# Wdd through x_sb in 16 KB runs, x by quads, generation by tile pairs, most stores behind Wdu

### Which function is being tuned?

```python
dWd = ((h_lang @ Wdd.T + bdd) * 0.1).reshape(B, 128, 512)   # Wdd: 65536 x 128, 33.5 MB
dWu = ((h_lang @ Wdu.T + bdu) * 0.1).reshape(B, 512, 128)   # Wdu: 65536 x 128, 33.5 MB
down = relu(einsum('bld,bnd->bln', x, Wd + dWd) + bd)
up = einsum('bln,bdn->bld', down, Wu + dWu) + bu
return x + up
```

### Which lines change?

The order in which the loads are issued, the sizes of the pieces and the order of TensorE's and VectorE's work are changed; the arithmetic is not. Wdd is loaded in 16 pieces of 2 MB (16 KB per partition) into the four half-quads of `x_sb` that x fills last; x comes in eight pieces of four batches and half of the width (16 KB per partition in a row); a generation is two tiles into a PSUM tile of two banks, which one transpose and one placing treat; two half down sums stand ahead of the last Wdd pair and two behind it; Wdu's ring serves Wdu alone, its first four tiles are issued among the x pieces; the stores of one quad of a chunk are 1 MB, and from the second one of chunk 1 on they wait for the last Wdu tile. Loops are written out. The diff shows the lines that are added and some that stay; what they replace stands in the listing above.

```diff
 BATCH, SEQ, DIM, NECK, COND = 16, 512, 512, 128, 128
 P = 128
 DCH = DIM // P
+CP = 2
+QUADS = 4
+QB = BATCH // QUADS
 QUAD = 32
 NQ = P // QUAD
 BANK = 512
 PER = BANK // QUAD
 TILE = NQ * BANK
 TILES = NECK * DIM // TILE
+PAIRS = TILES // 2
 CH_TILES = TILES // DCH
+CH_PAIRS = PAIRS // DCH
 RING = 4
+SLOTS = 4
 GEN_BANKS = 2
 MAIN_BANKS = 4
 DELTA_SCALE = 0.1
 def build(nc, wdd, wdu, bases, small, x, out):
     f32 = mybir.dt.float32
     ALU = mybir.AluOpType
     ACT = mybir.ActivationFunctionType
         def sem(name):
             return ctx.enter_context(nc.semaphore(name))
+        x_sb = sbuf("x_sb", [P, QUADS, DCH, QB, SEQ])
         neck = sbuf("neck", [P, BATCH, DCH * NECK])
         wu = sbuf("wu", [P, 2, BATCH, P])
         ring = sbuf("ring", [P, RING, TILE])
+        turned = sbuf("turned", [P, 2, 2 * BANK])
         base = sbuf("base", [P, DIM])
         small_sb = sbuf("small_sb", [P, QUAD + 1 + DCH])
         cond_t = small_sb[:, 0:QUAD]
         bd_col = small_sb[:, QUAD:QUAD + 1]
         BU = QUAD + 1
         raw = wu[:, 1].rearrange("p b n -> p (b n)").rearrange("p (k n) -> p k n", k=4)
+        gen_ps = [ctx.enter_context(nc.psum_tensor(f"gen_ps{n}", [P, 2 * BANK], f32)) for n in range(GEN_BANKS)]
         main_ps = [ctx.enter_context(nc.psum_tensor(f"main_ps{n}", [P, SEQ], f32)) for n in range(MAIN_BANKS)]
         bases_loaded = sem("bases_loaded")
         small_loaded = sem("small_loaded")
+        wdd_loaded = [sem(f"wdd_loaded{n}") for n in range(SLOTS)]
+        wdu_loaded = [sem(f"wdu_loaded{n}") for n in range(RING)]
+        x_loaded = [[sem(f"x_loaded{q}_{h}") for h in range(CP)] for q in range(QUADS)]
         base_made = sem("base_made")
         generated = sem("generated")
         gen_turned = sem("gen_turned")
         out_ready = sem("out_ready")
         out_stored = sem("out_stored")
+        def x_half(q, h):
+            return x_sb[:, q, CP * h:CP * h + CP, :, :].rearrange("p c b l -> p (c b l)")
+        def wdd_slot(s):
+            return x_half(2 + s // CP, s % CP)
+        def wdd_cols(s, h, j):
+            return x_sb[:, 2 + s // CP, CP * (s % CP) + h, j, :]
         block = ctx.enter_context(nc.Block())
         @block.sync
         def _(sp):
+            def load_x(q, h):
+                sp.dma_start(x_half(q, h), x[q, h]).then_inc(x_loaded[q][h], 16)
+            def load_wdu(t):
+                if t >= RING:
+                    sp.wait_ge(generated, TILES + t - RING + 1)
+                sp.dma_start(ring[:, t % RING, :], wdu[t]).then_inc(wdu_loaded[t % RING], 16)
+            for p in range(PAIRS):
+                if p >= SLOTS:
+                    sp.wait_ge(generated, 2 * (p - SLOTS) + 2)
+                sp.dma_start(wdd_slot(p % SLOTS), wdd[p]).then_inc(wdd_loaded[p % SLOTS], 16)
+                if p == PAIRS - 3:
+                    load_x(0, 0)
+            load_x(0, 1)
+            for h in range(CP):
+                load_x(1, h)
+            for s in range(SLOTS):
+                sp.wait_ge(generated, TILES - 2 * SLOTS + 2 * s + 2)
+                load_x(2 + s // CP, s % CP)
+                if s == 1:
+                    load_wdu(0)
+                    load_wdu(1)
+                if s == 2:
+                    load_wdu(2)
+                    load_wdu(3)
+            for t in range(RING, TILES):
+                load_wdu(t)
         @block.tensor
         def _(pe):
+            def refill(p):
+                if p >= GEN_BANKS:
+                    pe.wait_ge(gen_turned, p - GEN_BANKS + 1)
+            def gen_wdd(p):
+                refill(p)
+                pe.wait_ge(wdd_loaded[p % SLOTS], 16 * (p // SLOTS + 1))
+                for h in range(2):
+                    for j in range(NQ):
+                        last = nc.tensor.matmul(gen_ps[p % GEN_BANKS][QUAD * j:QUAD * j + QUAD, h * BANK:h * BANK + BANK],
+                                                cond_t, wdd_cols(p % SLOTS, h, j), start=True, stop=True)
+                    last.then_inc(generated, 1)
+            def gen_wdu(m):
+                refill(PAIRS + m)
+                for h in range(2):
+                    t = 2 * m + h
+                    pe.wait_ge(wdu_loaded[t % RING], 16 * (t // RING + 1))
+                    for j in range(NQ):
+                        last = nc.tensor.matmul(gen_ps[m % GEN_BANKS][QUAD * j:QUAD * j + QUAD, h * BANK:h * BANK + BANK],
+                                                cond_t, ring[:, t % RING, j * BANK:(j + 1) * BANK], start=True, stop=True)
+                    last.then_inc(generated, 1)
+            def down(b, h):
+                if h == 0 and b >= MAIN_BANKS:
+                    pe.wait_ge(relu_done, b - MAIN_BANKS + 1)
+                for c in range(CP * h, CP * h + CP):
+                    last = nc.tensor.matmul(main_ps[b % MAIN_BANKS][:, :], neck[:, b, c * NECK:(c + 1) * NECK],
+                                            x_sb[:, b // QB, c, b % QB, :], start=(c == 0), stop=(c == DCH - 1))
+                if h == CP - 1:
+                    last.then_inc(down_done, 1)
+            def up(c, b):
+                u = c * BATCH + b
+                if u < MAIN_BANKS:
+                    pe.wait_ge(relu_done, BATCH)
+                else:
+                    pe.wait_ge(out_ready, u - MAIN_BANKS + 1)
+                nc.tensor.matmul(main_ps[u % MAIN_BANKS][:, :], wu[:, c % 2, b, :],
+                                 neck[:, b, :], start=True, stop=True).then_inc(up_done, 1)
             pe.wait_ge(small_loaded, 16)
+            for p in range(PAIRS - 1):
+                gen_wdd(p)
+            pe.wait_ge(x_loaded[0][0], 16)
+            pe.wait_ge(weights_ready, PAIRS // 2)
+            down(0, 0)
+            down(1, 0)
+            gen_wdd(PAIRS - 1)
+            down(2, 0)
+            down(3, 0)
+            pe.wait_ge(weights_ready, PAIRS)
+            pe.wait_ge(x_loaded[0][1], 16)
+            for b in range(QB):
+                down(b, 1)
+            for h in range(CP):
+                pe.wait_ge(x_loaded[1][h], 16)
+                for b in range(QB, 2 * QB):
+                    down(b, h)
+            pe.wait_ge(x_loaded[2][0], 16)
+            for b in range(2 * QB, 3 * QB):
+                down(b, 0)
+            gen_wdu(0)
+            pe.wait_ge(x_loaded[2][1], 16)
+            for b in range(2 * QB, 3 * QB):
+                down(b, 1)
+            gen_wdu(1)
+            pe.wait_ge(x_loaded[3][0], 16)
+            for b in range(3 * QB, 4 * QB):
+                down(b, 0)
+            gen_wdu(2)
+            pe.wait_ge(x_loaded[3][1], 16)
+            down(12, 1)
+            down(13, 1)
+            gen_wdu(3)
+            down(14, 1)
+            down(15, 1)
             for c in range(DCH):
+                for k in range(CH_PAIRS):
                     if c < DCH - 1:
+                        gen_wdu((c + 1) * CH_PAIRS + k)
+                    if k == 0:
+                        pe.wait_ge(weights_ready, PAIRS + (c + 1) * CH_PAIRS)
+                    for b in range(k * QB, k * QB + QB):
+                        up(c, b)
         @block.vector
         def _(dve):
                     .then_inc(base_made, 1)
                 dve.wait_ge(base_made, which + 1)
+            def weights(p, dst, col):
+                dve.wait_ge(generated, 2 * p + 2)
+                nc.vector.transpose(turned[:, p % 2, :], gen_ps[p % GEN_BANKS][:, :]).then_inc(gen_turned, 1)
+                dve.wait_ge(gen_turned, p + 1)
+                delta = turned[:, p % 2, :].rearrange("p (q b) -> p b q", b=QUAD)[:, 0:BATCH, :]
                 nc.vector.scalar_tensor_tensor(out=dst, in0=delta, scalar=DELTA_SCALE,
+                                               in1=base[:, col:col + 2 * PER].unsqueeze(1)
+                                               .to_broadcast([P, BATCH, 2 * PER]),
                                                op0=ALU.mult, op1=ALU.add).then_inc(weights_ready, 1)
+            def neck_weights(p):
+                weights(p, neck[:, :, 2 * PER * p:2 * PER * p + 2 * PER], 2 * PER * p)
+            def up_weights(m):
+                col = 2 * PER * (m % CH_PAIRS)
+                weights(PAIRS + m, wu[:, (m // CH_PAIRS) % 2, :, col:col + 2 * PER], 2 * PER * m)
+            def add_x(c, b):
+                u = c * BATCH + b
+                dve.wait_ge(up_done, u + 1)
+                xo = x_sb[:, b // QB, c, b % QB, :]
+                nc.vector.scalar_tensor_tensor(out=xo, in0=main_ps[u % MAIN_BANKS][:, :],
+                                               scalar=small_sb[:, BU + c:BU + c + 1], in1=xo,
+                                               op0=ALU.add, op1=ALU.add).then_inc(out_ready, 1)
             dve.wait_ge(bases_loaded, 16)
             make_base(0)
+            for p in range(PAIRS):
+                neck_weights(p)
+            dve.wait_ge(weights_ready, PAIRS)
             make_base(1)
+            for m in range(CH_PAIRS):
+                up_weights(m)
```

(92 more changed lines are left out.)

12 lines of the change are left out of this document (removed).

### Where does the old version spend its time?

One profiled execution on the slowest core, in us unless ns is written; L12 is line 12 of the kernel. 1 busy time (PEld: TensorE's weight loads), 2 busy tenths in 40 slices (PEclk: granted clock), 3 DMA queues, 4 the chain that ended last, 5 costly groups with the idle time before them and its releaser, 6 DMA issues.

```text
span 263.4 us, 2523 instructions
## 1 busy us (share of the span) xinstructions
PE 206.4 (78%) x768; PEld 58.1 (22%) x768; DVE 129.0 (49%) x194; ACT 16.1 (6%) x20; POOL 0.2 (0%) x4
## 2 busy tenths in 40 slices
PE   0575666675842879999999997999778878877993
PEld 0000000000000033343333432222222222222441
DVE  0265645454550531012120123999757777667884
ACT  0000000000000004132142221000000000000000
POOL 0000000000000000000000000000000000000000
PEclk9997775766575559999999999999999999999999
DMA  6999999999999999999999843999999999996786
GB/s 257 427 424 419 425 422 422 419 424 423 422 408 427 410 415 412 415 415 410 413 414 417 358 163 124 379 403 394 419 429 424 430 424 427 425 429 272 308 355 253
DMA packets 16757, 101.81 MB, mean 386 GB/s; under 512 B 1648, under 2 KB 1648, under 8 KB 6896
## 3 DMA queue, kind: packets, MB, share of 16 engines
q1 hardware_dynamic: 13440, 83.89, 77.8%
q10 hardware_dynamic: 3312, 17.85, 16.5%
HBM read 84.95 MB, written 16.78 MB: 386 GB/s over the span
## 4 chain that ended last, share of the span: by engine, by line
DMA 48%; PE 47%; issue 2%; DVE 1%; SPq 1%; DVEq 0%
DMA ring<-wdd 27%; PE main_ps L152 22%; DMA ring<-wdu 21%; PE gen_ps L132 14%; PE main_ps L171 11%; DVE turned L185 1%; SPq L97 0%; DVE x_sb L225 0%; DVE neck L191 0%; SPq L102 0%; SPq L121 0%; DVEq L225 0%; DVEq L191 0%
## 5 line engine op out<-in xcount | busy, mean ns | idle before, releaser
L132 PE MATMUL gen_ps<-ring,small_sb 128*32 128x512 f32 x512 | 89.5, 779 | 51.2 <-DMA ring<-wdd 35.6
L185 DVE STREAM_TRANSPOSE turned<-gen_ps 128x512 f32<-128x512 f32 x64 | 45.9, 717 | 107.0 <-PE gen_ps L132 106.1
L171 PE MATMUL main_ps<-neck,wu 128*128 128x512 f32 x128 | 61.3, 612 | 0.0
L152 PE MATMUL main_ps<-x_sb,neck 128*128 128x512 f32 x128 | 59.1, 616 | 1.6 <-DVE neck L191 1.6
L225 DVE SCALAR_TENSOR_TENSOR x_sb<-main_ps,small_sb,x_sb 128x512 f32 x64 | 45.6, 744 | 1.7
L132 PEld LDWEIGHTS gen_ps<-ring,small_sb 128*32 128x32 f32 x512 | 11.3, 120 | 123.7 <-issue 62.7
L152 PEld LDWEIGHTS main_ps<-x_sb,neck 128*128 128x128 f32 x128 | 24.4, 196 | 37.2 <-issue 33.9
L171 PEld LDWEIGHTS main_ps<-neck,wu 128*128 128x128 f32 x128 | 22.3, 189 | 39.3 <-issue 23.7
L191 DVE SCALAR_TENSOR_TENSOR wu<-turned,base 128x256 f32 x32 | 19.2, 599 | 6.4 <-DVE turned L185 6.4
L191 DVE SCALAR_TENSOR_TENSOR neck<-turned,base 128x256 f32 x32 | 19.1, 596 | 4.9 <-DVE turned L185 4.9
L238 ACT ACTIVATE neck<-main_ps,small_sb 128x512 f32 x16 | 11.0, 687 | 32.7 <-PE main_ps L152 32.6
## 6 DMA issues: line engine op xcount, KB each, us to landing
ring<-wdd SPq DMA_DIRECT2D x32, 1024.0 KB, 7.9
ring<-wdu SPq DMA_DIRECT2D x32, 1024.0 KB, 13.4
x_sb<-x SPq DMA_DIRECT2D x8, 2048.0 KB, 22.3
out<-x_sb ACTq DMA_DIRECT2D x12, 1024.0 KB, 9.0
out<-x_sb ACTq DMA_DIRECT2D x7, 512.0 KB, 2.7
wu<-bases ACTq DMA_DIRECT2D x1, 1024.0 KB, 9.8
out<-x_sb ACTq DMA_DIRECT2D x2, 256.0 KB, 2.9
small_sb<-small ACTq DMA_DIRECT2D x1, 18.5 KB, 5.0
```

The source lines that it names most:

```text
L132: last = nc.tensor.matmul(gen_ps[bank][QUAD * j:QUAD * j + QUAD, :], cond_t, ring[:, slot, j * BANK:(j + 1) * BANK], start=True, stop=True)
L152: last = nc.tensor.matmul(main_ps[b % MAIN_BANKS][:, :], neck[:, b, c * NECK:(c + 1) * NECK], x_sb[:, c, b, :], start=(c == 0), stop=(c == ...
L171: nc.tensor.matmul(main_ps[u % MAIN_BANKS][:, :], wu[:, c % 2, b, :], neck[:, b, :], start=True, stop=True).then_inc(up_done, 1)
L185: nc.vector.transpose(turned[:, bank, :], gen_ps[bank][:, :]).then_inc(gen_turned, 1)
```

### What were the times without the change?

| | |
|---|---|
| time, median of 3 runs | 264.25 us (263.24 to 265.18) |
| span of the profiled execution | 263.4 us (the profile gives no other time of that execution) |
| bytes moved | 101.81 MB, mean 386 GB/s |
| TensorE, VectorE, ScalarE busy | 206.4, 129.0, 16.1 us |

### Faster or slower?

New time over old: 0.9664, so faster.

| | before | after |
|---|---|---|
| time, median | 264.39 us (263.24 to 265.18, 4 runs) | 255.64 us (254.67 to 256.22, 4 runs) |
| span of the profiled execution | 263.4 us | 253.4 us (its time: 255.22 us) |
| mean rate of the span | 386 GB/s | 402 GB/s |
| TensorE, VectorE busy | 206.4, 129.0 us | 194.0, 118.2 us |

The ratio is 0.9664, 95% interval 0.9622 to 0.9705: 8.8 us faster. The time of a run lies 1.8 us above its span wherever both are listed (255.22 and 253.4 here).

What follows compares the result with a forecast made beforehand. It took the DMA to bind until the last Wdd tile lands, then TensorE without gaps to 241.4 us, held stores nearly binding; 4.2 us for last add and store gave 245.6, plus 1.5 for slips: 247 us, range 243 to 255.

Steps and rivals of the forecast that it cites:

- The early down sums: Down stage: two half down sums ahead of the last Wdd pair take about 3.5 us; two fill the wait for weights.
- 9.19 us for the first two batches: Down stage: the down sums were put at 9.19 + 7 x 7.06 less 3.5 = 55.1 us.
- That TensorE would run without gaps in the up stage: Up stage: a pair of tiles and four up sums take 5.8 us, in which only 2 MB of Wdu come.
- the predicted 241.4 us: TensorE's end: 90.8, last pair 2.1, down sums 55.1, 32 Wdu tiles 32, 64 up sums 61.4 us.
- The last stores: End: 11.5 MB held, from about 216 us at about 420 GB/s, end near 243 us; last add and store need 4.2.
- the strongest way to be wrong: Held stores start late or run at 375 GB/s or less, and VectorE and TensorE wait for each other: 266 us.
- the 1.5 us allowed for slips: Added to 245.6 us because VectorE needs about 5.5 of each 5.8 us, so some slips.
- The longer runs: Wdd and x loads: little to give, as the DMA share is already 1.01; Wdd lands at about 91 us again.
- VectorE, busy for 5.5 of the 5.8 us: Each round: two transposes at 717 ns, two placings at 599, four adds at 744; some slips expected.

### Why was the prediction right about the direction and wrong about the size?

The prediction had said 247 us (243 to 255), faster; measured were 255.6 us beside 264.4 before.

**The main cause of the gain** is two moves in the order of the work. With the half down sums put back behind the last Wdd pair the kernel took 260.5 us; with only as many stores held back as before it took 260.4 us; with both undone it took 265.9 us, where the kernel before took 264.0 us beside it. These two parts are the whole gain, 4.9 and 4.7 us each alone and 10.3 together (good to one or two us), and the rest of the change costs about 1.9 us; which part of it was not tried.

**The early down sums: right.** The prediction took 3.5 us for two half sums ahead of the last pair, and let two more fill the wait for the last weights. It said that TensorE is never idle behind the last Wdd piece, but the chain of the kernel before has it waiting from 92.77 to 94.28 us; its sum left that wait out. Putting all four behind the wait made the trace 5.4 us longer up to the next stage: 3.5 us of work that no longer stands in idle time, 1.7 us of slower clock behind TensorE's waits and 0.2 us of a later start. The slower clock is what the prediction missed: it kept 9.19 us for the first two batches, where the others take 7.06. The price goes unchanged to the end: every mark behind it lies 5.4 us later.

**That TensorE would run without gaps in the up stage: wrong.** The prediction set the pace of a pair and four sums at 5.8 us, in which only 2 MB of Wdu come. But 5 MB of stores still go ahead of the last Wdu tile, and with them TensorE stood 5.3 us for Wdu tiles and then ran at the granted clock 0.50 from 182 to 188 us, where a tile and four sums took 3.1 us more than at the full clock. With all stores held, its waits vanished and it ended at 233.8 us instead of 243.6. It nonetheless ended near the predicted 241.4 us, because the sum had its pieces too dear: a generation took 0.93 us for a tile and not 1.0, an up sum 0.91 and in the last chunk 0.87 us and not 0.96. That is 2.4 us over 32 tiles and 4.1 us over 64 sums. That the end came within 2.2 us is luck: two errors nearly cancelled.

**The last stores: the step that failed.** The prediction let the held stores start at about 216 us, run at about 420 GB/s and end near 243 us, and so took only 4.2 us behind TensorE's last sum. They were let go at 223.05 us, when the last Wdu tile had landed, and ended at 253.4 us: 11.5 MB in 30.3 us is 380 GB/s. The start was 7 us late since Wdu's last tile waits for a ring slot, and so for a TensorE that had been kept waiting: it was asked for at 215.3 us and landed 7.8 us later. With all stores held it was let go at 212.3 us. Some 2 of the 7 us were in the working from the start, by an estimate: with the prediction's own pieces counted back from 241.4 us that request comes at 210.5 us, and 7.8 us more make 218.3, not 216. The rate was low at first, since the loads had drained before the stores were allowed to begin: 66, 16 and 115 GB/s in the microseconds from 221 to 224; from 230 us on it was 418 and 404. Between TensorE's last sum and the end lay 9.8 us, not 4.2. The prediction had named a late start and a low rate of the held stores as the strongest way to be wrong; both came, but nothing like the 266 us that it gave for them without a working.

**The sum of the miss**, 8.6 us: TensorE's end 2.2 late (243.6 against 241.4), the stretch behind it 5.6 too long, the time 1.8 us above the span on which the whole sum was worked out, 0.4 for the profiled run, which lay below the median, less the 1.5 us allowed for slips: 8.5, and 0.1 of rounding.

**Why an earlier TensorE does not help any more.** With every store held back TensorE ended 9.8 us earlier and the kernel took 257.4 us, 1.7 us more, with the stores alone running for the last 21 us. From there on the time is bound by when bytes can be moved. At the 427 GB/s of a full stretch, 101.84 MB take 238.5 us, and the span of 253.4 has 15 us of missing rate: at the start (262 GB/s over the first 7 us), at 140 to 150 us (267), near 222 us and in the last slice. The one fix tried for the second of these, two pairs of tiles generated ahead, gained nothing: 256.3 us. What would close it stays open.

**The longer runs: right that they give little.** 16 KB runs moved 433 and 427 GB/s against 424 and 421 with 8 KB, and the time was 255.6 against 255.9 us, no difference that can be told. The reason given, a DMA share of 1.01 already, is no proof of it: with all stores held a share of 1.00 stood beside 384 GB/s.

**VectorE:** the prediction feared that VectorE, busy for 5.5 of the 5.8 us of a pair of tiles and four sums, would cause slips (its rows add up to 5.6). It took two transposes as 2 x 717 ns; one of twice the width took 1250 ns, and the placing 1040 ns for 2 x 599, so that the work of a round is 5.3 us. Between matmuls of the up stage TensorE stood idle for Wdu tiles alone, never for VectorE.

### What carries over to other kernels?

When a transfer is held back to let another pass, the held bytes set a second end: let-go time plus bytes over rate. Work out both ends, TensorE's and the stores', each with the stalls that move the let-go time. Here holding 6, 11 and 16 MB gave 260.4, 255.6 and 257.4 us, with ends 3.4, 9.0 and 20.6 us behind the last add; amounts between these were not tried. Work that is ready should be put into the wait for the last piece of a stage, since it saves its own length and the slow clock behind the wait (here 3.5 and 1.7 us), and all that follows is earlier by as much. In a sum, put the result on the scale of the times and not of the span.

### What did the runs show of the hardware?

- A DMA share near 1 does not say that the DMA is at its limit. With all stores held, the row 180 to 190 us has share 1.00 at 384 GB/s, and TensorE never waited: 2.1 MB for each 5.48 us round is 383 GB/s, the pace of TensorE. With stores beside the loads the same share moved 424 to 428 GB/s. The GB/s have to be read, not the share alone.
- The chain of waits can end before the span does: here at 244.4 of 253.4 us, and with all stores held at 234.6 of 255.2 us. The stores behind it stand in no row of the chain.
- Letting stores go on a load's semaphore left the DMA of the kernel after with 66, 16 and 115 GB/s for three microseconds, the last landing on one side and the first packets on the other.
- A transpose of 128 x 512 took 717 ns and one of 128 x 1024 1250 ns. If the time is a fixed part and one that grows with the width, the fixed part is 184 ns, an estimate from these two sizes.
